# Experts' gates spread over the partitions by transfers from a DRAM scratch instead of by a matmul and a copy

## The chip, the cores and the metric

The kernel runs on the 8 cores of one Trainium2 chip, one image for each core, with no traffic between them. A time is the device time of the slowest core in microseconds. The kernel before takes 979.61 us (median of 3 runs, 979.19 to 980.27). In what follows PE is TensorE, DVE is VectorE, ACT is ScalarE, POOL is GpSimd and SP is SyncE, whose queue issues transfers.

## The reference

Each image of 56x56 positions with 64 channels is normalised in groups, gets a layer in which all positions interact by squared positive similarity, then a block of feed-forward, attention, convolution and feed-forward layers, and last a layer of experts, which is the one that the change touches:

```python
logits = einsum('bsd,de->bse', x, gate_w) + gate_b
probs = softmax(logits)
top_probs, top_idx = top_k(probs, 2)
top_probs = top_probs / sum(top_probs)
dispatch = sum(one_hot(top_idx, n_experts) * top_probs[..., None], axis=-2)   # 16 gates for a token, 14 of them zero
h1 = einsum('bsd,edh->bseh', x, w1)
h2 = einsum('bsd,edh->bseh', x, w2)
hidden = silu(h1) * h2
expert_out = einsum('bseh,eho->bseo', hidden, w3)
out = einsum('bseo,bse->bso', expert_out, dispatch)
```

Every one of the 16 experts is computed for all 3136 tokens, and its output is multiplied by the token's gate, which is zero for all but two experts of a token.

## The kernel before

Channels or hidden units lie on the 128 partitions and tokens on the free axis. The last block of the kernel does the experts in 7 chunks of 448 tokens (`NQC`, `QC`), and in each chunk the 16 experts one after the other, two experts forming a pair (8 pairs, `PAIRS`). The order on every engine is written out by hand, with semaphores between the engines; no scheduler changes it.

For expert e of chunk i, `pe_experts` makes both hidden layers with six matmuls (L1215), into one of 3 pairs of PSUM banks. ACT takes the silu of the one (L1265, `SL`), DVE multiplies it by the other (L1296, `HB`). For a pair q, `pe_pair` makes both experts' outputs (L1135), the first on partitions 0 to 63 and the second on 64 to 127 of bank 6. DVE multiplies them by the gates in `dve_scale` (L1285), which is done before the next pair may overwrite bank 6, and POOL adds the products up (L1309). At expert 3 of the next chunk `pe_finish` folds the two halves of the sum (L1182), DVE adds that to the output tile (L1290), and SP stores 448 tokens (L1590).

The gates come from the routing as a tile with tokens on the partitions (`DP`, 16 numbers for each token, f32). DVE makes two f16 parts of it (`DPX`, L1473 and L1475). At expert 13 of each chunk `pe_turn` turns the 448 tokens of the next chunk (L1155), and ACT copies the result to `DPT` (L1160), where expert numbers lie on the partitions and tokens on the free axis. `dve_scale` needs the gate of expert 2q on partitions 0 to 63 and that of expert 2q + 1 on 64 to 127. That spread is made for each pair by one matmul with a table of zeros and ones (`pe_spread`, L1171) into bank 7, and by a copy of ACT into `DB` (`act_spread`, L1242); there are 56 of each. Bank 7 is also where turns, folds and the token transposes (L1194, `pe_tokens`, in chunk 0 only) go, so these take turns in it.

Chunk 0 is special: the routing of the other 24 token tiles (`route(1, ...)`, L1434 to L1475) runs on DVE between its experts.

Of the kernel before, what the change touches and what calls it, by code (L numbers as in the profile page):

```python
# [21 lines left out]
TOK = 112  # L22
# [54 lines left out]
def build(nc, x, tables, trig, iota, sel, params, dw, w_conv, w_f1u, w_f1d, w_f2u, w_f2d,  # L77
          wqk, wv, wo, w_pw1, w_pw2, w_gate, b_gate, w_e1, w_e2, w_e3, out):
    with ExitStack() as ctx:
# [67 lines left out]
        SWAPS = [slice(CH * c + 2 * PAD if c else 0, CH * (c + 1) + 2 * PAD) for c in range(NCH)]  # L147
        SWAP_PARTS = [c + 1 for c in range(NCH)]
        kbf = KB[:, :, :].rearrange("p h t -> p (h t)").bitcast(F32)
        stage = kbf[:, 0:EXPERTS * HID].rearrange("p (e n) -> p e n", e=EXPERTS)  # L150
        stage3 = kbf[:, 2 * EXPERTS * HID:2 * EXPERTS * HID + EXPERTS // 2 * 128].rearrange("p (q n) -> p q n", n=128)
        HI4 = [Z2[:, :].bitcast(F16), G[:, :].bitcast(F16)]
# [20 lines left out]
        def isem(name):  # L173
            return sem(name)
# [30 lines left out]
        dp_zeroed, dp_turned, dp_copied, spread_ready, spread_copied = [  # L205
            isem(n) for n in ("dp_zeroed", "dp_turned", "dp_copied", "spread_ready", "spread_copied")]
        shift_added, out_added = isem("shift_added"), isem("out_added")

# [899 lines left out]
        with nc.Block() as block:  # L1110
# [26 lines left out]

            def spread_at(i, e, first):

                if e % 2 or (first and e == 0):  # L1140
                    return None
                return (i - 1, PAIRS - 1) if e == 0 else (i, (e - 2) // 2)

# [6 lines left out]
            def pe_turn(pe, c):  # L1152

                for t in range(TC):
                    mm = pe.matmul(ps[:, 7, TOK * t:TOK * (t + 1)], DPX[:, TC * c + t, :], ident16[0:TOK, 0:TOK], start=True, stop=True)  # L1155
                mm.then_inc(dp_turned, 1)

            def act_turn(act, c):
                act.wait_ge(dp_turned, c + 1)
                act.activation(DPT[:, QC * c:QC * (c + 1)], ps[:, 7, 0:QC], ACT.Copy).then_inc(dp_copied, 1)  # L1160

            def pe_spread(pe, i, q):

                pe.wait_ge(dp_copied, min(i + 1 + (2 * q + 2 > TURN_AT), NQC))
                if i == 0 and 2 * q + 2 > TOKENS_AFTER[0]:

                    pe.wait_ge(tok_copied, sum(e < 2 * q + 2 for e in TOKENS_AFTER))
                pe.wait_ge(spread_copied, i * PAIRS + (q + 1))
                if q == 1:
                    pe.wait_ge(fin_added, i + 1)  # L1170
                pe.matmul(ps[:, 7, 0:QC], sel16[0:C, q, :], DPT[0:C, ds(i * QC, QC)], start=True, stop=True).then_inc(spread_ready, 1)  # L1171

            def pe_finish(pe, i, last=False):

                pe.wait_ge(sum_done, i * (PAIRS - 1) + (PAIRS - 1 + 2 - last))
                pe.wait_ge(spread_copied, i * PAIRS + (PAIRS + 1 + (not last)))
                if last:
                    pe.wait_ge(scaled_ready, i * PAIRS + PAIRS + 2)
                for t in range(TC):
                    terms = [OF] + [TM[:, (PAIRS - 1) % 2, :]] * last  # L1180
                    for k, term in enumerate(terms):
                        mm = pe.matmul(ps[0:TOK, 7, C * t:C * (t + 1)], term[:, TOK * t:TOK * (t + 1)], tb("fold")[:, 0:C],  # L1182
                                       start=(k == 0), stop=(k == len(terms) - 1))
                mm.then_inc(fin_ready, 1)
# [18 lines left out]
            def pe_experts(pe, i, first):  # L1203
                for e in range(EXPERTS):

                    pe.wait_ge(hid_ready, i * EXPERTS + e + 1)
                    s = hidden_slot(i, e)
                    if first and e == 2:

                        pe.wait_ge(lo_ready, 4 * NCH - 2)  # L1210
                    terms = ((e_hi, 0), (e_hi, 1), (e_lo, 0))
                    for n, (w, part) in enumerate(terms):
                        for k in range(2):
                            rows = slice(C * k, C * (k + 1))
                            mm = pe.matmul(ps[:, 2 * s + k, 0:QC], w[rows, e, :], XHL[rows, part, ds(i * QC, QC)],  # L1215
                                           start=(n == 0), stop=(n == len(terms) - 1))
                    mm.then_inc(h_ready, 1)
                    if e == 2 and first:


                        pe.wait_ge(lo_ready, 4 * NCH)
                        pe_gates(pe, 1)
                        pe.wait_ge(route_step[0], 14)
                        pe_turn(pe, 0)
                    if spread_at(i, e, first):
                        pe_spread(pe, *spread_at(i, e, first))
                    if pair_at(i, e, first):
                        pe_pair(pe, *pair_at(i, e, first))
                    if e == 3 and not first:
                        pe_finish(pe, i - 1)  # L1230
                    if first and e in TOKENS_AFTER:
                        pe_tokens(pe, TOKENS_AFTER.index(e))
                    if e == TURN_AT and i + 1 < NQC:
                        if first:
                            pe.wait_ge(route_step[1], 14)
                        pe.wait_ge(spread_copied, i * PAIRS + (e - 1) // 2 + 1)
                        pe_turn(pe, i + 1)

            def act_spread(act, i, q):
# [37 lines left out]

            def dve_scale(dve, i, q):
                dve.wait_ge(eo_ready, i * PAIRS + (EO_SLOTS + q + 1))
                dve.wait_ge(spread_copied, i * PAIRS + (q + 2))  # L1280
                if q == 0:
                    dve.wait_ge(fin_ready, i + 1)
                else:
                    dve.wait_ge(sum_done, i * (PAIRS - 1) + max(q, 2))
                dve.tensor_tensor(TM[:, q % 2, :] if q else OF, DB[:, q % 2, :], ps[:, 6, 0:QC], ALU.mult).then_inc(scaled_ready, 1)  # L1285

            def dve_finish(dve, i):
                dve.wait_ge(fin_ready, i + 2)
# [23 lines left out]
            def _(pe):  # L1312
# [67 lines left out]
                pe_experts(pe, 0, True)  # L1380
                for i in range(1, NQC):
                    pe_experts(pe, i, False)
                pe_spread(pe, NQC - 1, PAIRS - 1)
                pe_pair(pe, NQC - 1, PAIRS - 1)
                pe_finish(pe, NQC - 1, last=True)

            @block.scalar
            def _(act):
                act.preload_act_table_set(LN_EXP)

                def inverse(u):
                    act.wait_ge(den_ready, u + 1)
                    if u >= NCH:
                        act.wait_ge(on_ready, u - NCH + 1)
                act_power(act, 0, inverse, lden_ready, rden_ready, lambda u: ps[:, u % 4, 0:CH], SQ, 0.0, -1.0, 2 * NCH)
                act_norm_pair(act, LN_CONV, "cb_conv")
                for c in range(NCH):
                    act.wait_ge(glu_ready, c + 1)
                    act.activation(SQ[:, hcol(c)], ps[:, 4 + c, 0:CH], ACT.Sigmoid, bias=pc("pw1_bg")).then_inc(sig_ready, 1)

                act.wait_ge(halo_ready, 4)
                act.wait_ge(ci_ready, NCH)
                for cols in SWAPS:
                    for row in range(2):
                        act.activation(CX[C * row:C * (row + 1), cols], CI[C * (1 - row):C * (2 - row), cols], ACT.Copy).then_inc(swap_ready, 1)
                for c in range(NCH):
                    act.wait_ge(conv_ready, c + 1)
                    act.activation(Z[:, hcol(c)], G[:, hcol(c)], ACT.Silu, bias=pc("bn_bias"), scale=pc("bn_scale")).then_inc(act_ready, 1)
                act.preload_act_table_set(LN_EXP)
                act_norm_pair(act, LN_FFN2, "cb_ffn2")  # L1410
                act_ffn(act, 1, "f2_b1")
                act.preload_act_table_set(LN_EXP)
                act_norm_pair(act, LN_OUT)
                for u, (c, h) in enumerate(DUPS):
                    act.wait_ge(dup_ready, 2 * NCH + u + 1)
                    act.activation(XHL[:, 0, HALF * h + CH * c:HALF * h + CH * (c + 1)], ps[:, 4 + u % 4, 0:CH], ACT.Copy).then_inc(hi_ready, 1)
                act.preload_act_table(ACT.Silu)
                act_tanh(act, 0)

                act_experts(act, 0, True)  # L1420
                for i in range(1, NQC):
                    act_experts(act, i, False)
                act_spread(act, NQC - 1, PAIRS - 1)

            @block.vector
            def _(dve):
                def route(group, stage):
# [39 lines left out]
                    else:  # L1467
                        dve.wait_ge(done, 11)
                        dve.tensor_tensor(DP[:, g, :], DP[:, g, :], OH[:, g, :], ALU.add).then_inc(done, 1)
                        dve.wait_ge(done, 12)  # L1470

                        dve.wait_ge(dp_zeroed, 1)
# [110 lines left out]
            @block.sync  # L1583
            def _(sp):

                for i in range(NQC):

                    sp.wait_ge(fin_added, i + 2)
                    tiles = slice(TC * i, TC * (i + 1))
                    sp.dma_start(out.rearrange("(n p) c -> p n c", p=TOK)[:, tiles], OUT[:, tiles, :]).then_inc(stored, 16)  # L1590
# [123 lines left out]
```

## Time and profile before

| | |
|---|---|
| median of 3 runs | 979.61 us |
| profiled execution, its own time | 982.83 us |
| its slowest core (core 5), first to last instruction | 980.9 us |
| the other cores | 971.3 to 978.1 us |
| PE / DVE / ACT / POOL busy, whole span | 91% / 72% / 66% / 14% |
| last block from its first expert matmul | 821.3 us to 980.9 us |
| chunks 1 to 6 of it | about 850 to 980.9 us |
| transfers in the whole kernel | 10393 packets, 11.91 MB |

The spans and rows below are those of core 5, and positions in time are counted from the start of its span. The shares for the whole span are a mean over stages with different limits; the change lies in the last sixth of the program, so the rows are read from there. A transfer shows as an issue on the queue of the engine that started it, and its work as packets on the core's 16 DMA engines.

### The profile page before, as it was taken

The page shows a single profiled execution, that of the slowest core. Times are in us where ns is not written, and L with a number is a line of the kernel's source. Part 1 is how long each engine was busy: PE and PEld are TensorE (multiplying, and loading weights), DVE is VectorE, ACT ScalarE, POOL GpSimd, SP SyncE. Part 2 cuts the span into 40 slices and gives each one's busy share as a digit, 9 for nine tenths or more (in the row PEclk, how much of TensorE's full clock was granted, in tenths as well). Part 3 has the DMA queues.
Part 4 walks back from the last instruction along what each step waited for, and adds up shares of the span by engine and source line. Part 5 has one row for each costly group of instructions (what it writes and reads, how often), then busy time and mean ns, then how long its engine had stood idle before and what let it go on. Part 6 is the DMA issues. An engine that isn't in the chain of part 4 may idle for free. (4 is left out here: it accounts for less than half of the span.)

```text
span 980.9 us, 19570 instructions; the slowest of 8 cores (971.3 to 980.9 us)
## 1 busy us (share of the span) xinstructions
PE 892.9 (91%) x7992; PEld 328.9 (34%) x7992; DVE 702.8 (72%) x997; ACT 649.7 (66%) x1267; POOL 136.8 (14%) x128
## 2 busy tenths in 40 slices
PE   4989999898598998998999999999898998899998
PEld 3433333333333332222222222223244433333333
DVE  2676777647699898998988989840069647877775
ACT  3545655775345768888888887899963476566654
POOL 0597000006000000000000000000100001334433
PEclk9998999998789999999999999999998998999999
DMA  8000000001700000000000000000000000000000
GB/s 205 2 1 1 1 1 1 0 1 26 172 1 2 1 3 1 1 2 1 2 2 1 1 2 1 2 2 2 2 0 1 1 1 1 1 11 6 6 6 10
DMA packets 10393, 11.91 MB, mean 12 GB/s; under 512 B 7904, under 2 KB 8736, under 8 KB 10144
## 3 DMA queue, kind: packets, MB, share of 16 engines
q1 hardware_dynamic: 9632, 8.41, 3.8%
q0 software_dynamic: 384, 1.61, 0.7%
q8 instruction: 63, 1.03, 0.4%
q10 hardware_dynamic: 288, 0.66, 0.3%
q14 instruction: 26, 0.21, 0.1%
HBM read 5.05 MB, written 0.80 MB: 6 GB/s over the span
## 5 line engine op out<-in xcount | busy, mean ns | idle before, releaser
L1058 ACT ACTIVATE PR<-ps 128x512 f32<-128x512 f32 (+2 forms) x700 | 333.5, 637 | 96.8 <-PE ps L1020 93.5
L743 DVE TENSOR_REDUCE pmx<-ps 128x2 f32<-128x896 f32 x343 | 356.2, 1086 | 50.1 <-PE ps L731 47.1
L1020 PE MATMUL ps<-QB,KB 98*32 98x512 f16 (+2 forms) x2800 | 202.4, 360 | 20.6 <-DMA KB<-G 8.6
L990 PE MATMUL ps<-PR,V 128*32 128x512 f32 (+2 forms) x1400 | 165.6, 547 | 1.1 <-ACT PR L1058 1.1
L452 DVE TENSOR_TENSOR PR<-PR 128x784 f32<-128x784 f32 x100 | 100.2, 1042 | 40.9 <-ACT PR L534 40.8
L534 ACT ACTIVATE PR<-ps 128x784 f32<-128x784 f32 x100 | 77.6, 823 | 61.5 <-PE ps L407 61.1
L1020 PEld LDWEIGHTS ps<-QB,KB 98*32 98x32 f16 x2800 | 62.1, 95 | 164.5 <-ACT PR L1058 101.7
L731 PE MATMUL ps<-G,hall 64*128 64x448 f16 x560 | 92.4, 360 | 11.4 <-DVE pmx L743 11.3
L1265 ACT ACTIVATE PR<-ps 128x448 f32<-128x448 f32 x112 | 61.1, 547 | 51.2 <-PE ps L1215 50.3
L1296 DVE TENSOR_TENSOR PR<-PR,ps 128x448 f32<-128x448 f32 x112 | 69.3, 621 | 33.1 <-ACT PR L1265 33.1
L426 PE MATMUL ps<-PR,V 128*64 128x392 f32 x400 | 79.2, 515 | 4.7 <-DVE PR L452 4.6
L1215 PE MATMUL ps<-XHL,e_hi 64*128 64x448 f16 x448 | 72.8, 358 | 0.4 <-DVE V L1438 0.4
L1575 POOL TENSOR_SCALAR X<-X,par 128x392 f32<-128x392 f32 x4 | 5.1, 1287 | 460.6 <-POOLq L963 460.6
L1309 POOL TENSOR_TENSOR PR<-PR 128x448 f32<-128x448 f32 x48 | 54.6, 1137 | 100.1 <-DVE PR L1285 100.1
L731 PEld LDWEIGHTS ps<-G,hall 64*128 64x128 f16 x560 | 24.8, 93 | 114.5 <-DVE pmx L743 57.1
L407 PE MATMUL ps<-XHL 64*128 64x392 f16 x600 | 60.8, 332 | 0.9 <-PEq L245 0.9
L1135 PE MATMUL ps<-PR,e 128*64 128x448 f32 x224 | 55.3, 572 | 4.1 <-DVE PR L1285 4.1
L1215 PE MATMUL ps<-XHL,e_lo 64*128 64x448 f16 x224 | 50.3, 355 | 0.0
L1072 DVE COPY XHL<-ps 128x512 f32<-128x512 f32 (+2 forms) x7 | 4.4, 622 | 58.7 <-PE ps L990 58.7
L990 PEld LDWEIGHTS ps<-PR,V 128*32 128x32 f32 x1400 | 35.3, 110 | 28.6 <-ACT PR L1058 12.8
L407 PEld LDWEIGHTS ps<-XHL 64*128 64x128 f16 x600 | 25.3, 95 | 44.8 <-ACT PR L534 26.0
L574 PE MATMUL ps<-QB,tab 128*128 128x392 f32 x80 | 35.1, 521 | 4.6 <-DVE QB L610 2.7
(223 smaller groups left out, 894.7 us busy)
## 6 DMA issues: line engine op xcount, KB each, us to landing
QB<-Z SPq DMA_DIRECT2D x8, 196.0 KB, 6.6
KB<-G SPq DMA_DIRECT2D x8, 196.0 KB, 8.2
KB<-in_w_e SPq DMA_DIRECT2D x2, 512.0 KB, 8.7
xt<-in_x SPq DMA_DIRECT2D x2, 392.0 KB, 6.8
KB<-XHL POOLq DMA_DIRECT2D x4, 196.0 KB, 6.7
QB<-XHL POOLq DMA_DIRECT2D x4, 196.0 KB, 9.5
out<-V SPq DMA_DIRECT2D x7, 112.0 KB, 2.0
tab<-in_tables ACTq DMA_DIRECT2D x1, 576.0 KB, 4.2
```

The source lines that it names most:

```text
L407: mm = pe.matmul(ps[:, 2 * s + h, 0:CH], XHL[rows, key_part, key0(j):key0(j) + 128], XHL[rows, part, ds(i * CH + HALF * h, CH)], start=(t ...
L426: mm = pe.matmul(ps[64 * h:64 * h + 64, 6 + i % 2, 0:CH], T0[:, k, :], SM[:, n % NSM, CH * h:CH * (h + 1)], start=(k == 0), stop=(k == KT ...
L452: dve.tensor_tensor(SM[:, n % NSM, :], r, r, ALU.mult).then_inc(simsq_ready, 1)
L534: act.activation(RL[:, n % RELU_SLOTS, :].rearrange("p (h n) -> p h n", h=2), ps[:, 2 * s:2 * s + 2, 0:CH], ACT.Relu).then_inc(relu_ready, 1)
L731: mm = pe.matmul(ps[:, bank + e, 0:QC], q, k, start=True, stop=True)
L743: dve.tensor_reduce(pmx[:, 2 * n:2 * n + 2, kc:kc + 1], ps[:, 3 + 2 * (g % 2):5 + 2 * (g % 2), 0:QC], AX.X, ALU.max).then_inc(max_read[g % ...
L990: mm = pe.matmul(ps[32 * h:32 * h + 32, 7, 0:w], V[:, k, 32 * h:32 * h + 32], PR[:, k % PV_SLOTS, h, 0:w], start=(k == 0), stop=(k == KT - 1))
L1020: mm = pe.matmul(ps[KEY_TILE * q:KEY_TILE * (q + 1), score_bank(i, n), 0:AWIDTHS[i]], KB[0:MROW + 2, h, keys], QB[0:MROW + 2, h, chunk(i)] ...
L1058: act.activation(PR[:, j % PV_SLOTS, h, 0:AWIDTHS[i]], ps[:, score_bank(i, n), 0:AWIDTHS[i]], ACT.Exp).then_inc(exp_ready, 1)
L1215: mm = pe.matmul(ps[:, 2 * s + k, 0:QC], w[rows, e, :], XHL[rows, part, ds(i * QC, QC)], start=(n == 0), stop=(n == len(terms) - 1))
L1265: act.activation(SL[:, e % NH, :], ps[:, 2 * hidden_slot(i, e), 0:QC], ACT.Silu).then_inc(gsilu_ready, 1)
L1296: dve.tensor_tensor(HB[:, e % NH, :], SL[:, e % NH, :], ps[:, 2 * hidden_slot(i, e) + 1, 0:QC], ALU.mult).then_inc(hid_ready, 1)
```

## The change

From chunk 1 on the gates reach all partitions by transfers. The turn of chunk c (c at least 1) now transposes the 16 columns of `DP` itself, in f32, into 16 partitions of bank 7, and ACT copies them to `GT`, an f32 tile on 16 partitions. SP stores these 16 rows of 448 numbers to a DRAM scratch, `gate_rows`, waits until they have landed, and then issues eight transfers, one for each pair: each reads two rows of the scratch, repeats each 64 times, and fills one of 14 buffers of 128 x 448 f32 (`GB`, in the space of `KB`, which is free by then). `dve_scale` reads that buffer and waits for its landing in place of `DB` and the ACT copy. A buffer is reused 14 pairs later, once the product that read it is done. Spread matmuls and their copies are left for chunk 0 alone: 8 of each, where there were 56. The two DVE instructions that made the f16 parts for the 24 later token tiles are gone, and the wait of `pe_turn` for them with them.

```diff
+        GATE_SLOTS = 14
+        GB = kbf[:, 0:GATE_SLOTS * QC].rearrange("p (a n) -> p a n", a=GATE_SLOTS)
+        GT = QB[0:EXPERTS, 2:4, :].rearrange("p h t -> p (h t)").bitcast(F32)
+        gate_rows = nc.dram_tensor("gate_rows", [EXPERTS, T], F32, kind="Internal").ap()
...
-                if e % 2 or (first and e == 0):
+                if e % 2 or (first and e == 0) or i > 1 or (i == 1 and e):
                     return None
...
+            def broadcast_of(i, q):
+                n = PAIRS * (i - 1) + q
+                return n % GATE_SLOTS, n // GATE_SLOTS
...
                 for t in range(TC):
-                    mm = pe.matmul(ps[:, 7, TOK * t:TOK * (t + 1)], DPX[:, TC * c + t, :], ident16[0:TOK, 0:TOK], start=True, stop=True)
+                    if c:
+                        mm = pe.transpose(ps[0:EXPERTS, 7, TOK * t:TOK * (t + 1)], DP[:, TC * c + t, :], tab[0:TOK, TAB["ident"], 0:TOK])
+                    else:
+                        mm = pe.matmul(ps[:, 7, TOK * t:TOK * (t + 1)], DPX[:, t, :], ident16[0:TOK, 0:TOK], start=True, stop=True)
...
+                if c:
+                    act.activation(GT[:, QC * c:QC * (c + 1)], ps[0:EXPERTS, 7, 0:QC], ACT.Copy).then_inc(dp_copied, 1)
...
                     if e == TURN_AT and i + 1 < NQC:
                         if first:
-                            pe.wait_ge(route_step[1], 14)
-                        pe.wait_ge(spread_copied, i * PAIRS + (e - 1) // 2 + 1)
+                            pe.wait_ge(route_step[1], 12)
+                            pe.wait_ge(spread_copied, (e - 1) // 2 + 1)
+                        else:
+                            pe.wait_ge(fin_added, i + 1)
                         pe_turn(pe, i + 1)
...
                 dve.wait_ge(eo_ready, i * PAIRS + (EO_SLOTS + q + 1))
-                dve.wait_ge(spread_copied, i * PAIRS + (q + 2))
+                if i:
+                    slot, turn = broadcast_of(i, q)
+                    dve.wait_ge(gate_landed[slot], 16 * (turn + 1))
+                    gates = GB[:, slot, :]
+                else:
+                    dve.wait_ge(spread_copied, q + 2)
+                    gates = DB[:, q % 2, :]
...
-                pe_spread(pe, NQC - 1, PAIRS - 1)
                 pe_pair(pe, NQC - 1, PAIRS - 1)
...
+                        if group:
+                            return
                         dve.wait_ge(done, 12)
...
+                def spread_gates(c):
+                    cols = slice(QC * c, QC * (c + 1))
+                    sp.wait_ge(dp_copied, c + 1)
+                    sp.dma_start(gate_rows[:, cols], GT[:, cols]).then_inc(rows_stored, 16)
+                    sp.wait_ge(rows_stored, 16 * c)
+                    for q in range(PAIRS):
+                        slot, turn = broadcast_of(c, q)
+                        if turn:
+                            sp.wait_ge(scaled_ready, 2 + PAIRS * c + q - GATE_SLOTS + 1)
+                        sp.dma_start(GB[:, slot, :], gate_rows[2 * q:2 * q + 2, cols].unsqueeze(1).broadcast_to([2, C, QC])).then_inc(gate_landed[slot], 16)
+
+                spread_gates(1)
                 for i in range(NQC):
-
+                    if i + 2 < NQC:
+                        spread_gates(i + 2)
                     sp.wait_ge(fin_added, i + 2)
```

What stands on PE around the turn in chunk 1, before. The tile `PR` holds `HB`, `XHL` the tokens, `e_hi`, `e_lo` and `e` the experts' weights, `sel` the table of zeros and ones, `QB` the f16 gates, `KB` now holds `GB`, and `V` holds `DP`:

```order
L1171 MATMUL ps<-QB,sel 128x448 [waits spread_copied,dp_copied]
L1215 MATMUL ps<-XHL,e_hi 128x448 [waits hid_ready]
L1215 MATMUL ps<-XHL,e_hi 128x448 x3
L1215 MATMUL ps<-XHL,e_lo 128x448 x2
L1135 MATMUL ps<-PR,e 64x448 [waits scaled_ready,hid_ready]
L1135 MATMUL ps<-PR,e 64x448
L1155 MATMUL ps<-ident,QB 128x112 [waits spread_copied]
L1155 MATMUL ps<-ident,QB 128x112 x3
```

The same place on PE after the change, with the next expert:

```order
L1233 MATMUL ps<-XHL,e_hi 128x448 x3
L1233 MATMUL ps<-XHL,e_lo 128x448 x2
L1140 MATMUL ps<-PR,e 64x448 [waits scaled_ready,hid_ready]
L1140 MATMUL ps<-PR,e 64x448
L1166 MATMUL ps<-tab,V 16x112 [waits fin_added]
L1166 MATMUL ps<-tab,V 16x112 x3
L1233 MATMUL ps<-XHL,e_hi 128x448 [waits hid_ready]
```

The spread before each odd expert is gone, and the turn has its new form and wait.

On SP, in the last block, before:

```order
L1583 UNCONDITIONAL_BRANCH [waits barrier_Pool_Activation_PE_DVE_SP_release]
L1590 DMA out<-V 112x4x64 [waits fin_added] x7
L1110 UNCONDITIONAL_BRANCH
L1593 UNCONDITIONAL_BRANCH [waits barrier_Pool_Activation_PE_DVE_SP_release]
L1592 UNCONDITIONAL_BRANCH [waits stored]
```

On SP after the change, from the start of the block to the third chunk's gates:

```order
L1615 DMA gate_rows<-QB 16x448 [waits dp_copied]
L1621 DMA KB<-gate_rows 128x1x448 [waits rows_stored]
L1621 DMA KB<-gate_rows 128x1x448 x7
L1615 DMA gate_rows<-QB 16x448 [waits dp_copied]
L1621 DMA KB<-gate_rows 128x1x448 [waits rows_stored]
L1621 DMA KB<-gate_rows 128x1x448 x5
L1621 DMA KB<-gate_rows 128x1x448 [waits scaled_ready] x2
L1629 DMA out<-V 112x4x64 [waits fin_added]
L1615 DMA gate_rows<-QB 16x448 [waits dp_copied]
L1621 DMA KB<-gate_rows 128x1x448 [waits scaled_ready,rows_stored]
```

SP's queue gets 6 stores and 48 reads beside the 7 stores of the output, each store of the output behind the gates of a later chunk. On DVE the product of a pair, before and after (lines 1285 and 1311), one place in chunk 2 each:

```order
L1285 TENSOR_TENSOR PR<-PR,ps 128x448 [waits fin_ready,spread_copied,eo_ready]
L1296 TENSOR_TENSOR PR<-PR,ps 128x448 [waits eo_ready,gsilu_ready] x2
L1285 TENSOR_TENSOR PR<-PR,ps 128x448 [waits sum_done,spread_copied,eo_ready]
```

```order
L1311 TENSOR_TENSOR PR<-KB,ps 128x448 [waits fin_ready,gate_landed_10,eo_ready]
L1322 TENSOR_TENSOR PR<-PR,ps 128x448 [waits eo_ready,gsilu_ready] x2
L1311 TENSOR_TENSOR PR<-KB,ps 128x448 [waits sum_done,gate_landed_11,eo_ready]
```

The order is the same, and the wait for ACT's copy has become one for a landing.

## Rows read from the trace of the kernel before

**Rows 1.** Cores: span and mean granted clock, the slowest core.
```profile
core 5: 980.9 us, clock 0.972
```
**Rows 2.** Windows of the last block: busy of each engine, granted clock, DMA share, GB/s.
```profile
850.00:970.00 120.00, 120.00 (x882) 43.55 (x878) 86.47 (x148) 70.92 (x150) 47.59 (x42) 1.00 0.03 7
```
**Rows 3.** Chain that ended last: a turn, a pair, a fold: start us, us, what.
```profile
869.42 0.30 PE ps L1155 x4
...
870.40 0.32 PE ps L1171
...
872.19 0.68 PE ps L1215 x6
872.87 0.18 PE ps L1171
873.05 0.57 PE ps L1215 x6
873.62 0.90 PE ps L1135 x4
...
876.85 0.99 PE ps L1182 x8
```
**Rows 4.** Timeline of chunk 0's end: start us, us, engine line.
```profile
841.00 0.65 PE L1194 MATMUL ps<-tab,X 128*112 128x128 f32 x4
841.58 0.55 PE L1215 MATMUL ps<-XHL,e_hi 64*128 64x448 f16 x4
...
846.13 0.36 DVE L1473 CAST QB<-V 112x384 f16<-112x384 f32 x1
...
847.00 0.62 DVE L1296 TENSOR_TENSOR PR<-PR,ps 128x448 f32<-128x448 f32 x1
...
849.61 0.54 ACT L1160 ACTIVATE QB<-ps 128x448 f16<-128x448 f32 x1 [1.60 <-PE ps L1155]
```
**Rows 5.** Chain that ended last, the tail: start us, us, what.
```profile
972.57 0.31 PE ps L1171
...
973.70 0.99 PE ps L1135 x4
...
974.71 0.63 DVE PR L1285
```
**Rows 6.** Timeline of DVE, chunks 1 and 2: a product, and the first of chunk 2.
```profile
874.89 0.61 DVE L1285 TENSOR_TENSOR PR<-PR,ps 128x448 f32<-128x448 f32 x1
...
878.22 0.61 DVE L1285 TENSOR_TENSOR PR<-PR,ps 128x448 f32<-128x448 f32 x1
```
**Rows 7.** Transfers, whole span: packets of GpSimd's queue, issues by line with KB, us to landing.
```profile
q0 software_dynamic: 384, 1.61, 0.7%
...
KB<-XHL POOLq DMA_DIRECT2D x4, 196.0 KB, 6.7
QB<-XHL POOLq DMA_DIRECT2D x4, 196.0 KB, 9.5
...
out<-V SPq DMA_DIRECT2D x7, 112.0 KB, 2.0
```
**Rows 8.** Transfers from 858.0 to 860.5: DMA busy in 40 slices, and the packets.
```profile
DMA  0000000000000000168878989533210000000000
...
q1 hardware_dynamic: 464, 0.11, 21.5%
```
**Rows 9.** Timeline of SP's queue from 858 to 859: a store's issue.
```profile
858.17 0.37 SPq L1590 DMA_DIRECT2D out<-V  x1
```
**Rows 10.** Transfers from 10.4 to 10.9: the packets of the loads.
```profile
DMA packets 99, 0.17 MB, mean 335 GB/s; under 512 B 6, under 2 KB 21, under 8 KB 99
```
**Rows 11.** Windows in which the 16 DMA engines are full, and one after PE's pause.
```profile
21.00:22.00 1.00, 1.00 (x3) 0.59 (x2) 0.57 (x1) 0.22 (x2) 0.00 (x0) 1.00 1.12 387
...
256.00:260.00 4.00, 1.21 (x8) 0.72 (x8) 0.42 (x4) 1.50 (x6) 0.00 (x0) 0.93 1.02 211
...
264.00:268.00 4.00, 1.63 (x15) 0.78 (x16) 0.06 (x1) 0.78 (x3) 0.00 (x0) 0.50 0.08 19
```

More of the change, by code:

```diff
@@ L207, in build @@
         shift_added, out_added = isem("shift_added"), isem("out_added")
+        rows_stored, gate_landed = isem("rows_stored"), [isem(f"gate_landed_{k}") for k in range(GATE_SLOTS)]
         SIM_SLOTS, RELU_SLOTS, SQ_SLOTS = 3, 5, NSM
@@ L1159, in act_turn @@
                 act.wait_ge(dp_turned, c + 1)
-                act.activation(DPT[:, QC * c:QC * (c + 1)], ps[:, 7, 0:QC], ACT.Copy).then_inc(dp_copied, 1)
+                if c:
+                    act.activation(GT[:, QC * c:QC * (c + 1)], ps[0:EXPERTS, 7, 0:QC], ACT.Copy).then_inc(dp_copied, 1)
+                else:
+                    act.activation(DPT[:, 0:QC], ps[:, 7, 0:QC], ACT.Copy).then_inc(dp_copied, 1)
             def pe_spread(pe, i, q):
-                pe.wait_ge(dp_copied, min(i + 1 + (2 * q + 2 > TURN_AT), NQC))
-                if i == 0 and 2 * q + 2 > TOKENS_AFTER[0]:
+                pe.wait_ge(dp_copied, 1 + (2 * q + 2 > TURN_AT))
+                if 2 * q + 2 > TOKENS_AFTER[0]:
                     pe.wait_ge(tok_copied, sum(e < 2 * q + 2 for e in TOKENS_AFTER))
                 pe.wait_ge(spread_copied, i * PAIRS + (q + 1))
-                if q == 1:
-                    pe.wait_ge(fin_added, i + 1)
                 pe.matmul(ps[:, 7, 0:QC], sel16[0:C, q, :], DPT[0:C, ds(i * QC, QC)], start=True, stop=True).then_inc(spread_ready, 1)
@@ L1175, in pe_finish @@
                 pe.wait_ge(sum_done, i * (PAIRS - 1) + (PAIRS - 1 + 2 - last))
-                pe.wait_ge(spread_copied, i * PAIRS + (PAIRS + 1 + (not last)))
+                if i == 0:
+                    pe.wait_ge(spread_copied, PAIRS + 1)
+                elif not last:
+                    pe.wait_ge(dp_copied, i + 2)
+                pe.wait_ge(fin_added, i + 1)
                 if last:
@@ L1234, in pe_experts @@
                         if first:
-                            pe.wait_ge(route_step[1], 14)
-                        pe.wait_ge(spread_copied, i * PAIRS + (e - 1) // 2 + 1)
+                            pe.wait_ge(route_step[1], 12)
+                            pe.wait_ge(spread_copied, (e - 1) // 2 + 1)
+                        else:
+                            pe.wait_ge(fin_added, i + 1)
                         pe_turn(pe, i + 1)
@@ L1279, in dve_scale @@
                 dve.wait_ge(eo_ready, i * PAIRS + (EO_SLOTS + q + 1))
-                dve.wait_ge(spread_copied, i * PAIRS + (q + 2))
+                if i:
+                    slot, turn = broadcast_of(i, q)
+                    dve.wait_ge(gate_landed[slot], 16 * (turn + 1))
+                    gates = GB[:, slot, :]
+                else:
+                    dve.wait_ge(spread_copied, q + 2)
+                    gates = DB[:, q % 2, :]
                 if q == 0:
@@ L1284, in dve_scale @@
                     dve.wait_ge(sum_done, i * (PAIRS - 1) + max(q, 2))
-                dve.tensor_tensor(TM[:, q % 2, :] if q else OF, DB[:, q % 2, :], ps[:, 6, 0:QC], ALU.mult).then_inc(scaled_ready, 1)
+                dve.tensor_tensor(TM[:, q % 2, :] if q else OF, gates, ps[:, 6, 0:QC], ALU.mult).then_inc(scaled_ready, 1)
             def dve_finish(dve, i):
@@ L1422, in _ @@
                     act_experts(act, i, False)
-                act_spread(act, NQC - 1, PAIRS - 1)
             @block.vector
```

## The prediction

> **What bounds the kernel now.** Read the cores first: core 5 sets the time, with a span of 980.9 us [rows 1]. The profiled execution took 982.83 us, 1.9 more than that span and 3.2 more than the median of 979.61; I work in the trace's positions and take differences over to the median. Then the window of chunks 1 to 6: PE is busy for all of its 120 us, DVE for 86.5, ACT for 70.9, POOL for 47.6, and the DMA engines for 3% of theirs [rows 2]. So PE alone bounds these chunks. The chain shows what a pair costs there: 872.19 to 874.52 is 2.33 us, of which 0.68 and 0.57 go to two experts' hidden layers, 0.18 to the spread matmul and 0.90 to the output pair [rows 3]. A chunk has eight of these, a turn of 0.30 and a fold of 0.99.
>
> **What goes from PE.** 48 of 56 spreads. Each is a row of 0.18 between two others on the chain, so that in between nothing else runs; the 48th, at 972.57, is followed by a wait of PE until 973.70 [rows 5] and is worth nothing. 47 x 0.187 (a step of 2.33 less its three other terms) = 8.8 us. The spread behind each turn had to wait for ACT's copy of that turn: 0.32 in place of 0.18 [rows 3], 0.14 in each of chunks 1 to 5, 0.7 us.
>
> **What comes to PE.** The turn is four f32 transposes in place of four f16 matmuls. The nearest row is the f32 transposes of L1194, four from 841.00 to the next matmul at 841.58, 0.58 against 0.30 [rows 3, 4]; theirs have 112 stationary columns and 128 moving, the new ones 16 and 112, so 0.28 more is an upper bound, and I take it: 5 x 0.28 = 1.4 us in chunks 1 to 5. It could be nothing.
>
> **Chunk 0.** Two DVE instructions go, from 846.13 to 847.00 where the next product starts [rows 4], 0.87 us on a stretch in which PE waits for DVE. The new turn takes 0.28 of it back: 0.6 us. ACT's copy for chunk 1 ended at 850.15 [rows 4] and would end at about 849.5.
>
> **DVE, ACT, POOL.** A product ended at 875.50 [rows 6], and PE's next output pair came 2.33 behind the one at 873.62, at 875.95, so 0.45 later; with 2.14 us a pair, DVE's three instructions of about 0.62 (1.85) still fit. ACT loses 48 copies, but it waits for PE, so that is worth nothing. The ACT copy of a turn is as long on 16 partitions as on 128, to go by its columns.
>
> If the gates are always there in time, the sum is -8.8 - 0.7 + 1.4 - 0.6 = -8.7 us, and the time 970.9.
>
> **Are they there in time?** That is decided by transfers that have no row: 2 source rows, each repeated 64 times, to 128 partitions. 128 x 1792 bytes is 229,376 bytes a pair, 11.0 MB for 48 pairs, against 11.91 MB for the whole kernel now. DVE's product now waits for the landing, and behind it in DVE's queue stand the next two experts' products; PE's next output pair waits for the product that is late, since bank 6 is single, and stops within three experts.
>
> How is a transfer dealt out? GpSimd's 8 transfers have 32 rows each and 384 packets together: 48 each, 32 rows and 16 more. SP's store has 112 x 4 runs and 464 packets: 448 and 16 more [rows 7, 8]. So each of these ends with one packet for each of 16 engines, and whole rows are the units dealt. Every transfer of the trace has an outer count that 16 divides. The new read does not: outermost its source has 2, with the 64 repeats inside, and its destination 128. If the outer count is what is dealt, at most 2 of the 16 engines can work on it, 64 packets of 1792 bytes each, and as all 48 transfers have the same shape they would queue on the same two.
>
> The Trainium skill ("DMA: Bandwidth & Descriptors", the section on why a DMA increments its semaphore by 16) states this as a rule: the number of engines is the largest up to 16 that divides the slowest dimension, other than 1, of both access patterns; its rules for kernel authors name a leading dimension below 16 as what confines a transfer. By it the read has 2 engines. No row here shows an outer count below 16, so the trace neither confirms nor contradicts it. The Trainium skill gives, in the specifications of the same page, about 27 GiB/s for an engine; at that, an estimate, a read would take 4.0 us and the sum below would be 1055.
>
> **The speed of an engine**, from rows. The fastest full microsecond has 387 GB/s on 16 engines, 24.2 each; the loads of 1.7 KB a packet (0.17 MB in 99 packets) 335 GB/s, 20.9 each; the scatters of whole rows 211, 13.2 each [rows 10, 11]. A read of 229,376 bytes on two engines then takes 4.74, 5.49 or 8.69 us. I take 4.74, as two engines have nobody to contend with. Below it, 10% faster than the best row is 4.31, since those 16 shared one source.
>
> **The sum.** ACT's copy at 849.5; the store of the rows lands 2.0 us after its issue [rows 7]; a read's first packet comes 0.85 after its issue (858.17, and the first busy slice at 859.0 [rows 8, 9]): the first packet at 852.5. Then 48 x 4.74 = 227.5. Between the reads of two chunks the small store of the next rows stands behind them on the same engines, and SP waits for it: 0.3 to land, 0.1 for SP, 0.85 to the next packet, about 1.3 us, five times, 6.5. The last read ends at 1086.5 and lands at 1086.8. From the last product (974.71) to the end (980.9) are 6.2 us [rows 1, 5], so the span ends at 1093, 112 later, and the time is 979.6 + 112 = **1092 us**. PE's 9.5 us are hidden in this. Nothing else comes up beside it: eight pairs, a fold and a turn of PE are 8 x 2.14 + 0.99 + 0.58 = 18.7 us a chunk, and 37.4 if the granted clock fell to 0.50 (1.2 GHz of 2.4), as it stood after the pause around 260 [rows 11], against 8 x 4.74 + 1.3 = 39.2 for the reads. The turn of the next chunk comes after the fifth product of eight, three reads ahead of its need. The ring of 14 never fills. With 5.49 for a read the time is 1128, with 8.69 it is 1282, with 4.31 it is 1071.
>
> **Rivals.**
> - *All 16 engines share a read*, because the repeats are dealt too. 229,376 bytes at 335 GB/s is 0.7 us, three times faster than a pair needs. The first gate of a chunk is the tight one: in chunk 1 a turn began at 869.42 and took 0.30, its copy takes 0.54 [rows 3, 4], so it was there at about 870.3, and the product was at 878.22 [rows 6]. Three spreads lie between; without them the product comes 7.3 after the copy. It needs 2.0 for the store and 0.1, 0.85, 0.7 and 0.3 for the read: 4.0. So nothing waits, and the time is 971. This is the case that ends on the other side. For it: the code asks for 128 separate destination rows. Against: the unit dealt in the rows above is the outer row.
> - *All 16 share it, but a chunk's first read is slow* (64 repeats of the same two lines at once, on 8 cores). The scatters took 6.7 to 9.5 us to land [rows 7]. With 2.0 + 0.1 + 9.5 = 11.6 against 7.3, DVE stands 4.3 us six times: 971 + 26 = 997. It decides from a landing of 5.2 us.
> - *Two engines, and slower ones*, as in the scatters: 1282, and between.
>
> **Chances.** They rest on one thing, what unit is dealt; each transfer in rows 7 and 8 shows whole outer rows, and none a finer unit. Two engines 0.86 (of which 0.05 above 1180); all 16 without a wait 0.10; all 16 with one 0.04. The forecast's own range is 1062 to 1180: 4.2 us a read at the low end, 6.5 at the high one. The case of 16 engines stays outside; it holds 1 in 10. What a measurement can tell from no change here is about 0.2%, 2 us. Faster by more: 0.10. Within: 0.01. Slower: 0.89.
>
> **What would show it.** In the profile after: reads of 224 KB that land one after the other some 4.7 us apart; 130 packets for each (128 and 2) where sixteen engines would leave 144; DMA engines busy for about 2/16 in the last stage; DVE L1311 waiting for a transfer as the largest wait there, PE idle for half of it, and chunks of about 39 us in place of 20.1 (8 x 2.33, 0.30, 0.14 and 0.99). The step on PE is right if a pair without a spread takes 2.14 us wherever the gates are there, and the turn at most 0.58. The forecast is wrong if the reads land 0.7 us apart and PE stays full, and only its size if the reads are evenly spaced at another distance than 4.7.

## The result, and the profile after

The changed kernel took 1099.2 us in its profiled execution. Set against the kernel before on the same chip it is slower by the factor 1.1224 (95% interval 1.1202 to 1.1246), which on 979.61 us is 1099.5. The forecast was 1092, a factor of 1.1147. (The plain median of its four executions is 1109.5; two of them, of 1120 and 1178 us, were in a slower state of the chip with a lower granted clock on one die, and the factor and all times below leave such executions out.)

The cores are again alike, 1088.6 to 1097.4 us. Core 5 is again the slowest [rows 1], with a lower clock. The two packet lines and the three issue lines of the page answer to [rows 7]:

```profile
core 5: 1097.4 us, clock 0.932
```
```profile
q1 hardware_dynamic: 16064, 19.59, 6.1%
q0 software_dynamic: 384, 1.61, 0.7%
...
KB<-gate_rows SPq DMA_DIRECT2D x48, 224.0 KB
...
out<-V SPq DMA_DIRECT2D x7, 112.0 KB, 12.5
```

Queue q1 had 9632 packets before. 6432 more are 48 x 130 for the reads and 6 x 32 for the stores of the rows: 128 + 2 a read, so two engines share one. The store of the output, which nobody changed, lands after 12.5 us in place of 2.0 [rows 7]: its packets stand behind reads.

The windows of the last block (length; busy and count of PE, PEld, DVE, ACT, POOL; granted clock, DMA share, GB/s) answer to [rows 2]:

```profile
850.00:890.00 40.00, 27.68 (x169) 9.00 (x165) 15.87 (x29) 11.54 (x22) 9.10 (x8) 0.84 0.13 48
890.00:930.00 40.00, 25.55 (x140) 8.76 (x140) 14.10 (x26) 9.48 (x18) 7.95 (x7) 0.78 0.14 50
850.00:970.00 120.00, 76.93 (x449) 26.10 (x445) 43.78 (x80) 30.28 (x56) 25.02 (x22) 0.82 0.14 49
890.00:896.00 6.00, 5.20 (x22) 2.64 (x24) 2.11 (x4) 0.70 (x2) 1.13 (x1) 0.50 0.10 27
```

PE was busy for all of these 120 us and is now for 76.9. DMA is busy for 0.14 of 16 engines, a little over two of them, at 49 GB/s where the full windows had 387 [rows 11]. In the last row the granted clock stands at 0.50 (1.2 GHz): PE had stood still for 2.31 us up to 886.29, and the clock fell within the microsecond from 887.

Who waits, from 850 to 1090 (engine line waited for: us in total, times, longest):

```profile
POOL PR L1335 <- DVE PR L1311: 190.0, 43, 12.0
...
DVE PR L1311 <- issue: 112.0, 39, 3.5
PE ps L1140 <- DVE PR L1311: 87.9, 46, 4.9
...
DVE PR L1311 <- DMA KB<-gate_rows: 28.9, 8, 5.0
```

POOL's number is the largest and costs nothing, as POOL only follows. The line that counts is DVE's product L1311, which multiplies a pair's outputs by its gates: 112.0 + 28.9 = 140.9 us idle before it, and PE waits for it 46 times. For most of it the trace names no releaser ("issue"); the 8 waits that it does name are for the gates. The timeline of DVE (start us, us, what, idle before it and its releaser) shows the beat, where [rows 3] had a pair every 2.33 us:

```profile
857.70 0.62 DVE L1311 TENSOR_TENSOR PR<-KB,ps 128x448 f32<-128x448 f32 x1 [1.75 <-DMA KB<-gate_rows]
862.18 0.62 DVE L1311 TENSOR_TENSOR PR<-KB,ps 128x448 f32<-128x448 f32 x1 [2.80 <-issue]
...
890.03 0.62 DVE L1311 TENSOR_TENSOR PR<-KB,ps 128x448 f32<-128x448 f32 x1 [2.83 <-issue]
898.17 0.62 DVE L1311 TENSOR_TENSOR PR<-KB,ps 128x448 f32<-128x448 f32 x1 [3.46 <-DMA KB<-gate_rows]
902.65 0.62 DVE L1311 TENSOR_TENSOR PR<-KB,ps 128x448 f32<-128x448 f32 x1 [2.80 <-issue]
```

Products of one chunk come about 4.5 us apart (4.52 in the middle of 42 steps), since that is how far apart their reads land; the experiments below show that it is the reads. Between two chunks, 890.03 to 898.17, it is 8.14, and 8.1 to 8.5 at all five places. In what follows such a place is called a seam. The chain that ended last shows what stands in this seam:

```profile
876.55 1.76 PE ps L1140 x4
878.31 0.86 PE ps L1166 x4
...
879.20 0.54 ACT QB L1174
...
879.76 10.36 DMA gate_rows<-QB
...
890.13 7.96 DMA KB<-gate_rows
...
898.17 0.63 DVE PR L1311
```

SP issued the small store of chunk 2's rows at 879.76, and it landed 10.36 us later, when the reads of chunk 1 were through. Only then may SP issue the next read, and the first gate is there 7.96 us after that. The transfers from 888 to 896, in 40 slices of 0.2 us, show that next to nothing moves in between:

```profile
DMA  1111100000000000090000000111111111111111
```

The reads end at about 889.6 and run steadily again from about 892.8, 2.7 us behind the issue. The 9 in the middle is two packets, which the transfers from 891 to 892 show by themselves:

```profile
DMA packets 2, 0.00 MB, mean 4 GB/s; under 512 B 0, under 2 KB 2, under 8 KB 2
q1 hardware_dynamic: 2, 0.00, 20.3%
```

A share of 20.3% of 16 engines in 1 us is 3.2 us of packet time, so these two first packets take 1.6 us each on average. The others run at two engines' 50 GB/s, which is about 0.07 us for a packet of 1792 bytes. So the first packets begin at about 891.45, 1.3 us after the issue, where the output's store had 0.85 [rows 8, 9], and then the first one on each engine is slow. The tail of the chain, which answers to [rows 5]:

```profile
1073.58 16.88 DMA KB<-gate_rows
...
1090.54 0.63 DVE PR L1311
...
1091.31 3.23 PE ps L1200 x16
```

### The profile page after: what moved, and what is told of

Its sections match the earlier page's. It is cut to its first block and busy times, and to the rows that moved or that the text cites. A ratio compares the mean times of both kernels' runs of the same rounds, so it can differ in the third digit from the quotient of the medians.

```text
span 1097.4 us, 19385 instructions; the slowest of 8 cores (1088.6 to 1097.4 us)
## 1 busy us (share of the span) xinstructions
PE 919.0 (84%) x7944; PEld 336.2 (31%) x7944; DVE 698.0 (64%) x995; ACT 634.6 (58%) x1219; POOL 137.7 (13%) x128
## 5 line engine op out<-in xcount | busy, mean ns | idle before, releaser
L1140 PE MATMUL ps<-PR,e 128*64 128x448 f32 x224 | 66.0, 666 | 91.2 <-DVE PR L1311 91.2
L1311 DVE TENSOR_TENSOR PR<-KB,ps 128x448 f32<-128x448 f32 x48 | 29.8, 621 | 144.8 <-issue 112.0
L736 PE MATMUL ps<-G,hall 64*128 64x448 f16 x560 | 92.3, 360 | 11.6 <-DVE pmx L748 11.4
L1233 PE MATMUL ps<-XHL,e_hi 64*128 64x448 f16 x448 | 76.8, 422 | 0.4 <-DVE V L1462 0.4
L1322 DVE TENSOR_TENSOR PR<-PR,ps 128x448 f32<-128x448 f32 x112 | 64.9, 615 | 3.6 <-ACT PR L1285 3.5
L1140 PEld LDWEIGHTS ps<-PR,e 128*64 128x64 f32 x224 | 14.0, 153 | 120.6 <-issue 119.8
## 6 DMA issues: line engine op xcount, KB each, us to landing
out<-V SPq DMA_DIRECT2D x7, 112.0 KB, 12.5
```

The source lines that it names most:

```text
L736: mm = pe.matmul(ps[:, bank + e, 0:QC], q, k, start=True, stop=True)
L1140: mm = pe.matmul(ps[64 * k:64 * k + 64, 6, 0:QC], e3[:, 2 * q + k, :], HB[:, (2 * q + k) % NH, :], start=True, stop=True)
L1322: dve.tensor_tensor(HB[:, e % NH, :], SL[:, e % NH, :], ps[:, 2 * hidden_slot(i, e) + 1, 0:QC], ALU.mult).then_inc(hid_ready, 1)
```

## The experiments

The edits are shown shortened: they leave out the increments of the semaphores, and write numbers for names.

**Are two engines the cause?** The theory: the reads' source has an outer count of 2, so two engines work and PE's gain lies hidden. Three kernels change that count in different ways, or keep it and change something else. The rival is that a line that is read 64 times at once is slow whatever engine does it.

*copies8* writes each gate row 8 times into the scratch and gives the read an outer count of 16:

```diff
-gate_rows = nc.dram_tensor("gate_rows", [EXPERTS, T], ...)
+gate_rows = nc.dram_tensor("gate_rows", [EXPERTS, 8, T], ...)
-sp.dma_start(gate_rows[:, cols], GT[:, cols])
+sp.dma_start(gate_rows[:, :, cols], GT[:, cols].unsqueeze(1).broadcast_to([EXPERTS, 8, QC]))
-sp.dma_start(GB[:, slot, :], gate_rows[2 * q:2 * q + 2, cols].unsqueeze(1).broadcast_to([2, C, QC]))
+sp.dma_start(GB[:, slot, :], gate_rows[2 * q:2 * q + 2, :, cols].rearrange("a r n -> (a r) n")
+             .unsqueeze(1).broadcast_to([16, 8, QC]))
```

> The scratch holds each row of gates 8 times, so that a read's source has an outer count of 16 (2 rows x 8 copies), each repeated 8 times; bytes, packets and buffers as in the changed kernel. If the outer count decides how many engines share a read: 16 engines, a read moves in about 0.7 us in place of 4.5, no product waits, and the time is 971 (967 to 976), faster than before. If instead repeated reads of one line are what is slow, the lines are still the same 3.6 KB read 64 times over in all, and the time stays above 1050.

Measured: 971.0 us, ratio 0.9901 (0.9867 to 0.9935) to the kernel before. 0.9901 / 1.1224 is 0.882: 12% less than the changed kernel by the outer count, with the same bytes read into the same tile.

*halves* keeps one copy and makes two reads to a pair, one for each expert, each with an outer count of 64; the product waits for both:

```diff
-sp.dma_start(GB[:, slot, :], gate_rows[2 * q:2 * q + 2, cols].unsqueeze(1).broadcast_to([2, C, QC]))
+for k in range(2):
+    sp.dma_start(GB[C * k:C * (k + 1), slot, :], gate_rows[2 * q + k:2 * q + k + 1, cols].broadcast_to([C, QC]))
-dve.wait_ge(gate_landed[slot], 16 * (turn + 1))
+dve.wait_ge(gate_landed[slot], 32 * (turn + 1))
```

> Two reads for a pair, one for each half of the partitions, each with a source and a destination of outer count 64 (one row repeated 64 times, the repeat outermost); the scratch as in the changed kernel. If the outer count decides: 16 engines, 96 reads of 0.35 us; SP needs about 0.6 us to issue each, 9.6 us a chunk, less than the 18.7 of PE; 971 (967 to 977). If repeated reads of one line are slow: above 1050.

Measured: 972.3 us (971.4 to 973.5), ratio 0.9905 (0.9879 to 0.993). One window of its last block and the issue line of its page:

```profile
850.00:950.00 100.00, 99.51 (x751) 36.40 (x747) 75.31 (x134) 49.55 (x92) 42.14 (x37) 1.00 0.41 108
```
```profile
KB<-gate_rows SPq DMA_DIRECT2D x96, 112.0 KB, 2.9
```

PE is full again, and the reads land in 2.9 us. Its chain in chunks 1 and 2 stands beside [rows 3]:

```profile
863.56 1.24 PE ps L1233 x12
864.80 0.90 PE ps L1140 x4
865.71 0.48 PE ps L1166 x4
...
872.69 1.00 PE ps L1200 x8
...
891.38 1.00 PE ps L1200 x8
```

A pair is 1.24 + 0.90 = 2.14 us, the turn 0.48, and from fold to fold 18.69 against 20.1 before. Ahead of each fold the chain now runs over DVE and POOL, with gaps of under 0.2 us.

*distinct* keeps the outer count of 2 and lets each of the 128 rows come from a different place of an input; the gates are then not those of the reference:

```diff
-sp.dma_start(GB[:, slot, :], gate_rows[2 * q:2 * q + 2, cols].unsqueeze(1).broadcast_to([2, C, QC]))
+sp.dma_start(GB[:, slot, :], w_e1[0:C].rearrange("r e n -> r (e n)")
+             .rearrange("r (a m) -> a r m", a=2)[:, :, 0:QC])
```

> The reads take 2 x 64 different runs of 1792 bytes of a weight table in place of 2 rows repeated 64 times; outer count 2, as in the changed kernel, same bytes and packets. The products are then multiplied by those numbers, so the gates are not applied from chunk 1 on. If the outer count decides: nothing changes, 1099 (1092 to 1106). If repeated reads of the same line are slow: clearly less, with 16 engines' worth of rate it would be 971.

Measured: ratio 1.1186 (1.114 to 1.1232). Its window shows the same 49 GB/s:

```profile
850.00:950.00 100.00, 63.84 (x350) 21.67 (x352) 34.42 (x64) 22.83 (x42) 18.56 (x17) 0.78 0.13 49
```

Repeating a line is not the cause: without a repeat it is as slow, and with 64 repeats on 16 engines (*halves*) it is fast. The rival falls.

**Does it go by the count?** *copies2* and *copies4* are *copies8* with 2 and 4 in place of 8: outer counts of 4 and 8.

> As copies8 with 2 copies, so an outer count of 4. If the outer count decides: 4 engines, 4.53 / 2 = 2.27 us a read; a chunk is then 8 x 2.27 + 3.7 for the seam between chunks = 21.9 us against 18.7 of PE, so the reads still bound it: about 852.6 + 48 x 2.27 + 5 x 3.7 + 7 = 987, 988 for the time (980 to 1000). If the cause is anything but the outer count, it stays at 1099.

Measured: 994.5 us, ratio 1.0121 (1.0085 to 1.0157), within the range expected and 7 above the value (4 by the ratio). The window, and products on DVE in one chunk and across a seam:

```profile
850.00:950.00 100.00, 86.16 (x610) 30.74 (x607) 62.48 (x110) 39.71 (x74) 33.02 (x29) 0.95 0.26 86
```
```profile
876.17 0.62 DVE L1312 TENSOR_TENSOR PR<-KB,ps 128x448 f32<-128x448 f32 x1 [2.71 <-DMA KB<-gate_rows]
...
893.10 0.61 DVE L1312 TENSOR_TENSOR PR<-KB,ps 128x448 f32<-128x448 f32 x1
900.21 0.62 DVE L1312 TENSOR_TENSOR PR<-KB,ps 128x448 f32<-128x448 f32 x1 [3.69 <-DMA KB<-gate_rows]
```

The DMA share doubles to 0.26. The seam is visible here too: 7.11 from 893.10 to 900.21, of which a fold and a pair explain about 3; its five seams are 6.1 to 7.1, where 3.7 + 2.27 = 6.0 was expected.

> The source has an outer count of 8, so 8 engines share a read: 16 packets of 1792 bytes on each. With outer counts of 2 and 4 the reads came every 4.53 us and at about 86 GB/s, so here one should take about 1.13 us, half of what PE needs for a pair (2.14). Theory (the number of engines decides, and only whether a read is faster than a pair): nothing waits, 972 (969 to 976), like outer counts of 16 and 64. I also expect the first packets of a chunk's first read about 1.5 us after its issue: 3.0 us with 64 packets on an engine, 1.9 with 32, 1.2 with 8. Rival (an engine's speed falls with so many cores reading from 8 engines each, or the order of the engines leaves some doubly loaded): between 976 and 995.

Measured: 974.7 us, ratio 0.9929 (0.9909 to 0.9949), 3 to 4 us above the two versions on 16 engines that ran beside it (below); the intervals overlap a little, and the trace shows where time is lost. The main step was right (8 engines are faster than PE needs), but "nothing waits" was not. DVE's product waited for a transfer 4 times, 4.0 us in total, each time for the first gates of a chunk, as here:

```profile
896.67 0.62 DVE L1312 TENSOR_TENSOR PR<-KB,ps 128x448 f32<-128x448 f32 x1 [2.19 <-DMA KB<-gate_rows]
```

SP's queue there: the store of 112 KB is issued at 887.11, and the reads follow only at 891.74.

```profile
887.11 0.60 SPq L1616 DMA_DIRECT2D gate_rows<-QB  x1
891.74 5.00 SPq L1622 DMA_DIRECT2D KB<-gate_rows  x8
```

That store took longer than the others (4.6 us; four of the six took 2.8), and from the read's issue to the product it is 4.9 more. The product after a fold comes 7.3 us behind the store's issue where nothing is late (866.78 to 874.07 in *halves*). So 4.6 + 4.9 = 9.5 is 2.2 late, and 2.85 + 5.02 at the seam before is 0.5 late. The length of the store is one part and the first read the other: *copies8* stores 224 KB in 3.9 us, longer than these 2.8, but from its read's issue to the product it is 3.35 (869.77 to 873.12), and that just fits. In *halves* the store has 28 KB, and the next read follows 1.6 us behind it (866.78 to 868.36). Why one store of *copies4* took 4.6 us is not shown.

**What is PE's part worth by itself?** *no_transfers* leaves out the store and the reads from chunk 1 on, and its products use what chunk 0 left in the spread buffers; the gates of these chunks are not applied:

```diff
-dve.wait_ge(gate_landed[slot], 16 * (turn + 1))
-gates = GB[:, slot, :]
+dve.wait_ge(spread_copied, PAIRS + 1)
+gates = DB[:, q % 2, :]
-spread_gates(1)
-    if i + 2 < NQC:
-        spread_gates(i + 2)
```

> Leaves the store and the reads of the gates out: from chunk 1 on the products use the gates that are left in DB from chunk 0, so this part of the output is not computed. What is left is the effect of the missing spreads, the new turn and the two missing DVE instructions alone. My sum for that is -8.7 us, 971 (968 to 974). If the spread matmuls were hidden behind something (DVE's products, POOL's sums), it is 976 or more.

Measured: 972.3 us, ratio 0.9901 (0.9867 to 0.9935), the same as *halves* and *copies8*. The chain goes from a fold at 874.14 to the next at 892.83, again 18.69. So PE's part is worth 1.0%, or 9 to 10 us (6 to 13 by the interval); and 11 MB of reads cost nothing measurable beside it once 16 engines share them.

**What makes the seam?** In *act_store* ACT issues the store on its own queue, behind its copy; the reads stay on two engines:

```diff
 # ACT, behind the copy of chunk c's turn
+act.wait_ge(dp_copied, c + 1)
+act.dma_start(gate_rows[:, QC * c:QC * (c + 1)], GT[:, QC * c:QC * (c + 1)]).then_inc(rows_stored, 16)
 # SP, spread_gates
-sp.wait_ge(dp_copied, c + 1)
-sp.dma_start(gate_rows[:, cols], GT[:, cols]).then_inc(rows_stored, 16)
```

> The store of the next chunk's rows to the scratch is issued on ACT's queue right behind the copy, and no longer on SP's behind the reads; the reads are as in the changed kernel (outer count 2). The seam between two chunks' reads is 3.7 us in the changed kernel. If it is there because the store stands behind the reads and SP waits for it before it issues: the seams go, 5 x 3.7 = 18.5 us, 1081 (1077 to 1086). If SP itself cannot run ahead (it stands 4.4 us in each issue), the seam stays at 2.8, from an issue to the first packet, and the time falls by 5 at most, 1094 or more.

Measured: 1082.4 us (1080.3 to 1082.6), ratio 1.1024 (1.0992 to 1.1056): 17 us less than the changed kernel by the times, 20 by the ratios. Across the seam the products keep their beat:

```profile
885.66 0.62 DVE L1313 TENSOR_TENSOR PR<-KB,ps 128x448 f32<-128x448 f32 x1 [2.92 <-issue]
890.17 0.62 DVE L1313 TENSOR_TENSOR PR<-KB,ps 128x448 f32<-128x448 f32 x1 [2.83 <-issue]
894.77 0.61 DVE L1313 TENSOR_TENSOR PR<-KB,ps 128x448 f32<-128x448 f32 x1
899.23 0.62 DVE L1313 TENSOR_TENSOR PR<-KB,ps 128x448 f32<-128x448 f32 x1 [1.25 <-DMA KB<-gate_rows]
```
```profile
880.22 4.15 DMA gate_rows<-QB
```

The store lands after 4.15 us in place of 10.36, early enough for SP to issue the next reads while the last ones still run. The five seams took 41.6 us in the changed kernel and take 24.1 here, 17.5 less, which is the gain. So the seam is the store's place behind the reads and the idle of the two engines that follows from it.

**A version that beats both, and whether the store matters there.** *halves* is such a version. *halves_act* adds the edit of *act_store* to it; *halves_again* is *halves* once more in the same set of runs.

> Two reads to a pair, on all 16 engines, and the store on ACT's queue. With the reads on two engines moving the store gave 17 us, since the store no longer stood behind the reads of the chunk before. Theory: that queue was the only thing it removed. In the halves version the reads are through long before the next store, so the store never stands behind anything, and the time stays 972 (970 to 974). Rival (the first gate of a chunk is late on some core, since only about 4 us lie between the store's issue and the first product in chunk 1): 1 to 3 us faster, 969 to 971, and faster than the halves version of the same job.

> The halves version as before, on the same chip as the two others, so that they can be told apart to 0.2%: 972 (970 to 974), a ratio of 0.99 to the kernel before. If it comes out apart from its first 0.9905 by more than its interval, differences of that size between versions mean nothing.

Measured: 970.9 us and a ratio of 0.9903 (0.9882 to 0.9924) for *halves_act*; 970.2 us and 0.9896 (0.9872 to 0.992) for *halves_again*. They cannot be told apart, and the repeat agrees with the first 0.9905. In *halves* SP has issued a chunk's last read at 879.0, it lands some 3 us later, and SP issues the next store at 885.5, so the store has nothing to stand behind, and its queue is worth nothing. The simpler *halves* is the one to keep, 1.0% faster than the kernel before.

## Why the prediction was right or wrong

**The bound and its reason: right.** The step on which 0.86 of the chance lay, that the outer count is what is dealt, is shown from both sides. Outer counts of 2, 4, 8, 16 and 64 gave 1.122, 1.012, 0.993, 0.990 and 0.990 of the time before, with a DMA share of 0.14, 0.26 and 0.34 for the first three. The Trainium skill's rule ("DMA: Bandwidth & Descriptors", the section on why a DMA increments its semaphore by 16) names exactly this, and the runs agree with it: 130 packets a read at an outer count of 2, and the shares above.

**The read: mis-sized.** 4.52 us in place of 4.74, so 229,376 bytes / 2 / 4.52 = 25.4 GB/s an engine, 5% above the 24.2 taken from the fullest microsecond. The 27 GiB/s an engine that the Trainium skill gives ("DMA: Bandwidth & Descriptors", Specifications) would have given 4.0 us and 1055, an estimate; here the measurement decides, and the engines of this kernel did not reach that rate. The 42 steps inside chunks took 191.2 us where 199.1 were forecast: -7.9.

**The seam: mis-sized by nearly three.** 1.3 us was forecast, and at the first seam it was 8.14 - 4.52 = 3.6. The step that failed is "0.85 to the next packet", which came from a store of 448 short packets over 16 engines. Here 1.3 us pass to the first packet, and the first packets then take 1.6 us in place of 0.07, for which the forecast had no term: 2.7 to 2.8 in place of 0.85. The store's landing and SP's step took about 0.5 (889.6 to 890.13) in place of 0.4. A read lands with the slower of its two engines, which may be the last 0.2 to 0.3 us. The five seams took 41.6 us where 5 x 6.04 = 30.2 were forecast: +11.4. Why they differ, 8.13 to 8.52, is not shown.

**Left out.** Two of the 42 steps took longer, 875.78 to 881.00 and one of 5.11 us, 1.3 us together and counted above. No store of the output was on its way at the first of them; what made them long stays open. The tail is 6.9 in place of 6.2: the fold's 16 matmuls took 3.23 us at a granted clock of 0.50, where before they took 2.57 with 0.66 over the last 7 us.

**The sum.** The first product was forecast for 857.6 and came at 857.70. 0.1 - 7.9 + 11.4 + 0.7 = +4.3, from 1093 to a span of 1097.4. Two errors, -7.9 of the read and +11.4 of the seam, largely cancelled; without that luck the distance would have been that of one of them. The other 2.9 us of the distance between 1092 and 1099.2 come from the profiled execution: before, it lay 3.2 above the median, which the forecast took off; of the changed kernel the profiled execution lay at the others, 1099.22 against 1099.05, so there was nothing to take off.

**Chunk 0: the size right, its parts not shown.** ACT's copy was forecast to end at about 849.5 and ended at 847.94. But this cannot be read as the change's doing. From 829 to 838 the granted clock was 0.79 before and 1.00 after, and products before the place of the change came 1.4 us earlier already (the output pair of 840.10 at 838.72). What is left, 0.8 us, fits the 0.87 of the two DVE instructions. ACT's copy 1.6 us early, the store 0.4 faster than 2.0, and 3.25 us from the issue to steady packets in place of 0.85 put these at 852.8 where 852.5 was forecast. That the first product is where it was forecast is again three errors that cancelled.

**PE's part: right, the turn at less than its bound.** The pair took 2.14 as forecast (the 0.187 for a spread is more than the 0.18 that its own terms leave, and 2.33 - 2.14 is 0.19), and the turn 0.48 at full clock where 0.58 was the upper bound: 0.18 more than before in place of 0.28, 0.5 us over five chunks. The sum of -8.7 met -9 to -10 in *no_transfers* and *halves*, within their intervals. In the changed kernel nothing of it is left, since PE waits 46 times for DVE.

**PE idle for half: not so.** Idle was 36%, since PE's work itself took longer. The clock stood at 0.82 in these 120 us, and at 0.50 an output pair took 1.76 us in place of 0.90 (876.55). As forecast, this cost nothing in the chunks: 37.4 us of work at 0.50 is still less than the 40.2 of the reads (7 x 4.55 + 8.3). At the tail it cost the 0.7 above.

**The rivals.** With 16 engines the time was forecast as 971, and it is 970 to 972 once they do share a read. The margin of 7.3 us for a chunk's first gate is what *halves* shows (866.78 to 874.07). The slower two engines (1282) are excluded by 4.52 us a read. The rival of a slow first read did not happen at 16 engines, but a small form of it did at 8: in *copies4* the first gates are late by 0.5 to 2.2 us.

## What to carry to other kernels

- Before you move work from a full engine to DMA, read the outermost count of both sides of the transfer. A repeat that is nested inside a count of 2 leaves 14 of 16 engines idle, and here that turned a gain of 1.0% into a loss of 12%; two transfers with the repeat outermost brought it back.
- A small transfer that others wait for should not be issued behind large ones on the same engines. Here it landed after 10.4 us in place of 1.6, and moving it to another queue gave 17 us, though only as long as the large ones were slow.
- A latency taken from a transfer of another shape is not a value: the 0.85 us of a store became 2.7 for a read, and with it one of the two largest errors.

## What the runs showed of the hardware

The time from a chunk's first read's issue to steady traffic is longer with 8 or fewer engines than with 16. It is read from the issue on SP's queue and the slices of the transfers:

| engines that share a read | packets on each | issue to steady traffic, us | from |
|---|---|---|---|
| 16 (*halves*) | 4 | 1.1 to 1.2 | 851.07 to 852.2, 868.36 to 869.6 |
| 16 (*copies8*) | 8 | 1.2 | 850.22 to 851.4, 869.77 to 871.0 |
| 8 (*copies4*) | 16 | 2.1 to 2.5 | 851.42 to 853.6, 870.70 to 872.8, 891.74 to 894.2 |
| 4 (*copies2*) | 32 | 1.9 to 3.8 | 847.72 to 850.0, 870.15 to 872.0, 916.59 to 920.4 |
| 2 (changed kernel, *distinct*) | 64 | 2.6 to 3.2 | 849.55 to 852.8, 890.13 to 892.8, 846.59 to 849.2 |

A first packet begins 1.2 to 1.7 us after the issue in nearly all of these, whatever the count; the rest is that the first packets take long, 1.6 us in place of 0.07 in the changed kernel. There is no clear order between 8, 4 and 2 engines, and one kernel varies from chunk to chunk. For *copies4* I had expected 1.5 from a straight line through the others, and it was 2.1 or more; so the line does not hold, and what sets this time stays open.

SP stands in the issue once the reads are slow. In the changed kernel the median issue of a read took 4.41 us, and eight of them, from 849.55, held SP for 26.12:

```profile
849.55 26.12 SPq L1621 DMA_DIRECT2D KB<-gate_rows  x8
879.76 2.46 SPq L1615 DMA_DIRECT2D gate_rows<-QB  x1
```

In *copies8* eight issues took 5.25 us. So a slow transfer holds back whatever stands behind it on its queue long before a ring of buffers or a semaphore says so.
